# Middle attention in plain fp32: product in two halves of query columns, one copy of the turned probabilities, scores three items ahead

## The chip, the cores and the metric

One NeuronCore of a Trainium2 chip runs one program. The metric is device time in microseconds of one execution; the median of three is given. All times inside the kernel are read from one profiled execution, counted from the start of its span.

## The reference

The model is two blocks on 625 nodes of 512 features. Each block adds to x a message-passing part and an attention part on the normalised x, and then a "ffn" part on the normalised result. This text is about the ffn part of the first block, which is itself an attention with 8 heads of 64:

```
q, k, v  = (x @ wq), (x @ wk), (x @ wv), split in 8 heads of 64
scores   = q @ k.T / sqrt(64)            # 625 x 625 for each head
attn     = softmax(scores)
out      = (attn @ v) of all heads @ wo
```

A small router picks one of three weight sets. Everything is fp32.

## The kernel before

The 625 nodes are T = 5 tiles of P = 125 rows; a row of 625 is padded to NT = 628 and often treated as two halves of HN = 314 columns. TensorE multiplies most operands in a reduced format (fp32r) with a number split in two: ScalarE rounds a value to its upper part (`upper`), another engine subtracts to get the rest (`rest`, VectorE, or `split_weight` for weights), and `product` is three matmuls: upper x upper, upper x rest, rest x upper.

PSUM is used as four slots of two banks. The list UNITS orders all pieces of work that go through a slot; each unit waits in `begin` until the unit that had its slot before is drained. Two counters tell that: units named in BY_SCALAR are drained by ScalarE, the others by VectorE. A unit's result is announced by one count on `filled`. Engines work in their written order, and wait on counts only.

The middle attention is these units: v1 (3 units, 60 matmuls, value rows), then the list ATTENTION of scores, turned probabilities (probT) and products (attn), then proj1. An item is one head and one tile of 125 queries: 40 items. For item i:

- score (TensorE): four matmuls of 314 columns into a row of 625 scores,
- VectorE: negative row maximum, ScalarE: exponential into `prob` (four buffers) with the row sum, VectorE: reciprocal, POOL: multiplication,
- probT (TensorE): five transposes of 125 x 125, which come LAG = 2 items behind the scores. ScalarE copies the upper part of the turned tile into PTh in two instructions (four tiles, then the fifth, which lies in the slot's second bank), VectorE writes the rest into PTl in two.

When a head's five tiles are turned, attn (TensorE) multiplies them with the head's values: 2 halves x 5 tiles x 3 matmuls = 30 matmuls of 314 columns. ScalarE and VectorE split its 64 x 628 result into XTh and XTl for proj1. `attention_steps` writes the order out by hand; around a product the score and the transposes of the next item are drawn together.

All engines follow the same list: `for part, n in ATTENTION` on TensorE and ScalarE, and a loop over items on VectorE, where the maximum of item i is followed by the reciprocal of item i - 1 and the rests of the step before. On ScalarE the upper part of the weight L1_q comes between v1 and the loop. On POOL the split of L1_q comes before the 40 multiplications. SP loads weights in order, each load waiting until its buffer's earlier weight was split.

Matmuls of the attention product show under lines L1612 to L1614 (`product`), rests under L1079, upper parts under L792; L1812 and L1813 are scores, L1833 transposes, L1324 maxima, L937 exponentials, L1329 reciprocals, L729 POOL's multiplications, L684 POOL's weight split, L1338 the rest of four turned tiles, L948 the upper part of four turned tiles.

Of the kernel before, what the change touches and what calls it, by code (L numbers as in the profile page):

```python
# [13 lines left out]
N = 625  # L14
# [61 lines left out]

LAG = 2
UNITS += [("mean", 0), ("hidden", 0), ("logits", 0)] + [(s, i) for s, n in (("xt1", T), ("q1", K), ("k1", K), ("v1", 3)) for i in range(n)]
ITEMS = HEADS * T


def attention_steps(i):


    done = i - LAG
    return (i if i < ITEMS else None, done // T - 1 if done > 0 and done % T == 0 else None,
            done if 0 <= done < ITEMS else None)

ATTENTION = []
for i in range(ITEMS + LAG + 1):
    if attention_steps(i - 1)[1] is None:
        steps = (i, i + 1) if attention_steps(i)[1] is not None else (i,)
        for s, part in enumerate(("score", "attn", "probT")):
            ATTENTION += [(part, attention_steps(n)[s]) for n in steps if attention_steps(n)[s] is not None]
UNITS += ATTENTION
# [6 lines left out]
UNITS += [(s, i) for s, n in (("length", 1), ("xt3", T), ("dist", 1), ("outT", T), ("final", 3)) for i in range(n)]  # L105
BY_SCALAR = {"score", "qT2", "ov1"}

SPLIT = {"xt0", "xwl", "kv0", "ct0", "xt1", "q1", "k1", "v1", "probT", "attn", "xt2", "kv2", "ct2", "xt3", "outT"}

# [14 lines left out]
for n in range(NUMBER[("xwl", 0)], NUMBER[("agg", 2)] + 1):  # L124
    SLOT[UNITS[n]] = 3 - (n - NUMBER[("xwl", 0)]) % 2
for m in range(len(TILES)):
    SLOT[("proj2", m)] = m % 2
# [53 lines left out]
def build(nc, A, out):  # L181
    with ExitStack() as ctx:
# [109 lines left out]
        with ExitStack() as s:  # L292
            queries_both = sb("queries_both", [128, HEADS, NT], F32R, s)
            keys_high = sb("keys_high", [128, HEADS, NT], F32R, s)
            VFh = sb("VFh", [P, T, D], F32R, s)
            VFl = sb("VFl", [P, T, D], F32R, s)
            PTh = sb("PTh", [P, T, NT], F32R, s)
            PTl = sb("PTl", [P, T, NT], F32R, s)
            prob = sb("prob", [P, 4, NT], F32, s)
            keys_low_b = sb("keys_low_b", [128, HEADS // 2, NT], F32R, s)  # L300
# [362 lines left out]
        def _(pool):  # L663
# [120 lines left out]
        def _(act):  # L784
# [139 lines left out]
            weight_upper(WEIGHT["F_o"])  # L924
            for m, tiles in enumerate(TILES):
                u = ("v1", m)
                wait_filled(u)
                upper(u, VFh[:, tiles[0]:tiles[-1] + 1], slot(u)[0:P, 0:len(tiles), :])
            weight_upper(WEIGHT["L1_q"])
            for part, n in ATTENTION:  # L930
                if part == "score":
                    item = n
                    u = ("score", item)
                    act.wait_ge(max_ready, item + 1)
                    if item >= 4:
                        act.wait_ge(filled, NUMBER[("probT", item - 4)] + 1)
                    a.activation(prob[:, item % 4, 0:N], score_row(u)[:, 0:N], ACT.Exp, bias=negmax[:, item:item + 1],  # L937
                                 accum_out=rowsum[:, item:item + 1]).then_inc(drained_s, 1)
                if part == "attn":
                    head = n  # L940
                    u, o = ("attn", head), 64 * (head % 2)
# [102 lines left out]
        def _(dve):  # L1044
# [262 lines left out]
            for f in range(K):  # L1307
# [6 lines left out]
                ins.then_inc(drained_v, 1)  # L1314
            for m, tiles in enumerate(TILES):
                u, j = ("v1", m), slice(tiles[0], tiles[-1] + 1)
                rest(u, VFl[:, j], slot(u)[0:P, 0:len(tiles), :], VFh[:, j])
            v.memset(PTh[:, :, N:NT].bitcast(F32), 0.0)
            v.memset(PTl[:, :, N:NT].bitcast(F32), 0.0).then_inc(pt_padded, 1)
            for i in range(ITEMS + LAG + 2):  # L1320
# [10 lines left out]
                _, head, turned = attention_steps(i - 1)  # L1331
                if head is not None:
                    u, o = ("attn", head), 64 * (head % 2)
                    rest(u, halves(XTl[o:o + 64, head // 2]), slot(u)[o:o + 64, :, 0:HN], halves(XTh[o:o + 64, head // 2]))
                if turned is not None:
                    u, c = ("probT", turned), tile_columns(turned % T)
                    dve.wait_ge(upper_ready, splits(u))
                    v.tensor_tensor(PTl[:, 0:4, c], slot(u)[0:P, 0, 0:4 * P].rearrange("p (k n) -> p k n", k=4),  # L1338
                                    PTh[:, 0:4, c].bitcast(F32), ALU.subtract)
                    rest(u, PTl[:, 4, c], slot(u)[0:P, 1, 0:P], PTh[:, 4, c])  # L1340
            for m, tiles in enumerate(TILES):
# [259 lines left out]
        def _(pe):  # L1601
# [197 lines left out]
            node_columns("k1", WEIGHT["F_k"])  # L1799
            node_rows("v1", WEIGHT["F_v"])  # L1800
            pe.wait_ge(pt_padded, 1)
            for part, n in ATTENTION:
                if part == "score":
                    item = n
                    u, head = ("score", item), item // T
                    begin(u)
                    if item == 0:
                        wait_drained(pe, ("k1", K - 1))
                    c = tile_columns(item % T)
                    for h in range(2):  # L1810
                        keys = slice(h * HN, (h + 1) * HN)
                        mm(score_row(u)[:, keys], queries_both[:, head, c], keys_high[:, head, keys], start=True, stop=False)  # L1812
                        ins = mm(score_row(u)[:, keys], queries_both[:, head, c], keys_low(head)[:, keys], start=False, stop=True)  # L1813
                    finish(ins)
                if part == "attn":
                    head = n
                    u, c = ("attn", head), slice(head // 2 * 128, head // 2 * 128 + 128)
                    begin(u)
                    wait_drained(pe, ("probT", T * head + T - 1))
                    for h in range(2):  # L1820
                        queries = slice(h * HN, (h + 1) * HN)
                        for t in range(T):
                            ins = product(slot(u)[:, h, 0:HN], (VFh[:, t, c], VFl[:, t, c]), (PTh[:, t, queries], PTl[:, t, queries]),
                                          t == 0, t == T - 1)
                    finish(ins)
                if part == "probT":
# [4 lines left out]
                    for t in range(T):  # L1831
                        dst = slot(u)[0:P, t // 4, (t % 4) * P:(t % 4 + 1) * P]
                        ins = nc.tensor.transpose(dst, prob[:, turned % 4, tile_columns(t)], ident[0:P, 0:P])  # L1833
                    finish(ins)
            wait_drained(pe, ("attn", HEADS - 1))
            node_rows("proj1", WEIGHT["F_o"])
# [207 lines left out]
```

## Time and profile before

| | us |
|---|---|
| median of three runs (2522.32 to 2525.54) | 2522.67 |
| profiled execution | 2526.19 |
| its span | 2524.4 |
| PE busy | 2397.8 (95%) |
| PE weight loads | 1997.5 (79%) |
| DVE busy | 1785.0 (71%) |
| ACT busy | 919.9 (36%) |
| POOL busy | 1603.8 (64%) |

PE is TensorE (PEld its weight loads, which run beside the matmuls), DVE is VectorE, ACT is ScalarE, SP the engine that issues most DMAs. A matmul's shown duration includes its flight through the array, so consecutive matmuls overlap in the records; what one costs in a row is the distance between starts. The granted clock is 1.00 at TensorE's full 2.4 GHz, and a stretch at the lower level (1.2 GHz) pulls the mean below it. "[1.08 <-DVE negmax L1324]" behind an instruction is the idle time of its engine before it and what ended it.

Shares over the whole span say little here: from some 860 us on it is the last stage of the second block. The middle attention lies between 392 and 528 us.

### The profile page before, as it was taken

The numbers are of one execution on the slowest core, as the hardware profiler recorded it, in microseconds if no ns is written. First come the engines' busy times: TensorE is split into PE (matmuls) and PEld (weight loads), VectorE is DVE, ScalarE is ACT, GpSimd is POOL, SyncE is SP. The second block draws the span as 40 slices with busy tenths as digits, with TensorE's granted clock in tenths as the row PEclk, the third lists the DMA queues.
The fourth block names the chain that finished last, engine by engine and source line by source line (L and its number), as shares of the span: only waits on it lengthen the run. The fifth ranks groups of instructions, "written<-read, shape, count | busy, mean of one in ns | idle before, by whom it ended". The sixth has DMA issues, their size and how long they took to land.

```text
span 2524.4 us, 34180 instructions
## 1 busy us (share of the span) xinstructions
PE 2397.8 (95%) x11520; PEld 1997.5 (79%) x11520; DVE 1785.0 (71%) x2593; ACT 919.9 (36%) x1124; POOL 1603.8 (64%) x721
## 2 busy tenths in 40 slices
PE   6989978888999799999999999999999999999999
PEld 6878867776899677777777777777777777777777
DVE  8983236647999677777777777777777777777775
ACT  3741226622899523223223223232332332232321
POOL 0023413228888657777777777777777777777773
PEclk9998979989999789999999999999999999999999
DMA  3014120023434102121212121212121212122211
GB/s 79 17 54 156 46 67 18 1 71 74 122 88 117 50 34 95 72 100 66 100 66 100 66 100 66 100 66 100 66 100 66 100 68 98 71 95 77 89 66 38
DMA packets 49888, 190.87 MB, mean 76 GB/s; under 512 B 13301, under 2 KB 17912, under 8 KB 33445
## 3 DMA queue, kind: packets, MB, share of 16 engines
q1 hardware_dynamic: 35728, 177.90, 20.2%
q0 software_dynamic: 13200, 10.75, 2.0%
q10 hardware_dynamic: 900, 1.44, 0.2%
q8 instruction: 36, 0.59, 0.1%
q14 instruction: 24, 0.19, 0.0%
HBM read 177.54 MB, written 12.35 MB: 75 GB/s over the span
## 4 chain that ended last, share of the span: by engine, by line
PE 87%; DVE 8%; ACT 2%; issue 1%; POOL 1%; DMA 0%; SPq 0%; ACTq 0%; DVEq 0%; POOLq 0%
PE PS L1612 25%; PE PS L1614 25%; PE PS L1613 25%; PE PS L1875 4%; PE PS L1876 4%; PE PS L1690 2%; DVE hotS L1106 1%; DVE hotD L1107 1%; DVE negmax L1324 1%; PE PS L1627 1%; DVE XTl L1079 0%; ACT XTh L792 0%; PE PS L1754 0%; DVE PTl L1338 0%; POOL Wl L684 0%
## 5 line engine op out<-in xcount | busy, mean ns | idle before, releaser
L1562 DVE SCALAR_TENSOR_TENSOR XN<-PS,attn,XN 125x512 f32<-125x512 f32 x1083 | 805.6, 749 | 441.0 <-PE PS L1614 432.5
L774 POOL TENSOR_TENSOR OPl<-TS,OPh 128x1024 fp32r<-128x1024 f32 x256 | 676.8, 2644 | 117.3 <-ACT OPh L1016 117.3
L774 POOL TENSOR_TENSOR OPl<-RAW,OPh 128x1024 fp32r<-128x1024 f32 x192 | 554.9, 2890 | 274.7 <-ACT OPh L1016 274.6
L1612 PE MATMUL PS<-OPh,XTh 128*125 128x512 f32 x1280 | 507.1, 396 | 2.0 <-DVE attn L1516 2.0
L1614 PE MATMUL PS<-OPh,XTl 128*125 128x512 f32 x1280 | 505.6, 395 | 0.0
L1613 PE MATMUL PS<-OPl,XTh 128*125 128x512 f32 x1280 | 503.3, 393 | 0.0
L1016 ACT ACTIVATE OPh<-TS 128x1024 fp32r<-128x1024 f32 x256 | 271.8, 1062 | 529.0 <-PE PS L1614 519.0
L1016 ACT ACTIVATE OPh<-RAW 128x1024 fp32r<-128x1024 f32 x192 | 203.9, 1062 | 581.0 <-PE PS L1614 581.0
L1612 PE MATMUL PS<-OPh,Sh 128*125 128x512 f32 x1024 | 404.8, 395 | 4.2 <-DVE XN L1559 4.2
L1614 PE MATMUL PS<-OPh,Sl 128*125 128x512 f32 x1024 | 403.9, 394 | 0.0
L1613 PE MATMUL PS<-OPl,Sh 128*125 128x512 f32 x1024 | 402.6, 393 | 0.0
L1613 PEld LDWEIGHTS PS<-OPl,XTh 128*125 128x125 f32 x1280 | 238.4, 186 | 60.3
L1614 PEld LDWEIGHTS PS<-OPh,XTl 128*125 128x125 f32 x1280 | 237.7, 186 | 61.1
L1612 PEld LDWEIGHTS PS<-OPh,XTh 128*125 128x125 f32 x1280 | 237.3, 185 | 60.1 <-DVE attn L1516 2.2
L1612 PEld LDWEIGHTS PS<-OPh,Sh 128*125 128x125 f32 x1024 | 189.9, 185 | 51.5 <-issue 4.6
L1614 PEld LDWEIGHTS PS<-OPh,Sl 128*125 128x125 f32 x1024 | 190.2, 186 | 48.2
L1613 PEld LDWEIGHTS PS<-OPl,Sh 128*125 128x125 f32 x1024 | 190.4, 186 | 47.8
L684 POOL TENSOR_TENSOR Wl<-Wraw,Wh 128x2048 fp32r<-128x2048 f32 x13 | 65.1, 5009 | 240.5 <-ACT Wh L802 240.4
L1875 PE MATMUL PS<-hotE,msgh 125*128 125x314 f32 x660 | 195.3, 313 | 5.6 <-issue 2.8
L1876 PE MATMUL PS<-hotE,msgl 125*128 125x314 f32 x660 | 192.2, 307 | 0.0
L1875 PEld LDWEIGHTS PS<-hotE,msgh 125*128 125x128 f32 x660 | 124.1, 188 | 10.7 <-issue 4.5
L744 POOL DMA_INDIRECT gatW<-nodes,dstI x90 | 113.3, 1259 | 27.4 <-issue 26.2
(313 smaller groups left out, 3362.4 us busy)
## 6 DMA issues: line engine op xcount, KB each, us to landing
RAW<-in_values SPq DMA_DIRECT2D x64, 2048.0 KB
filters<-filt SPq DMA_DIRECT2D x14, 672.0 KB
fil<-filters SPq DMA_DIRECT2D x11, 840.0 KB
Wraw<-in_ffn SPq DMA_DIRECT2D x4, 1024.0 KB, 5.8
Wraw<-in_L_q SPq DMA_DIRECT2D x2, 1024.0 KB, 5.1
Wraw<-in_L_k SPq DMA_DIRECT2D x2, 1024.0 KB, 8.6
Wraw<-in_L_v SPq DMA_DIRECT2D x2, 1024.0 KB, 8.8
gatW<-nodes,dstI POOLq DMA_INDIRECT x90
```

What stands on the lines that cost most here:

```text
L684: g.tensor_tensor(Wl[SIDE[w]][:], Wraw[SIDE[w]][:], Wh[SIDE[w]][:].bitcast(F32), ALU.subtract).then_inc(w_split, 1)
L744: g.indirect_dma_start(gats[c % RING][:, u, :], None, nodes, bass.IndirectOffsetOnAxis(ap=dstI[:, t:t + 1], axis=0)).then_inc(gathered[c % ...
L774: g.tensor_tensor(OPl[:, j], operand_source(j, parity), OPh[:, j].bitcast(F32), ALU.subtract).then_inc(op_lower, 1)
L1016: a.activation(OPh[:, j], operand_source(j, parity), ACT.Copy).then_inc(op_upper, 1)
L1106: v.tensor_scalar(hotS[:, parity, u, :], iota16[:, 0:N + 1], srcF[:, bass.ds(t, 1)], None, ALU.is_equal)
L1562: v.scalar_tensor_tensor(out=XN[:, t], in0=PS[0:P, bank, :], scalar=w, in1=XN[:, t], op0=ALU.mult, op1=ALU.add).then_inc(v_added, 1)
L1612: mm(dst, lh, rh, start=start, stop=False, skip_group_check=resumed)
L1613: mm(dst, lh, rl, start=False, stop=False, skip_group_check=resumed)
L1614: return mm(dst, ll, rh, start=False, stop=stop, skip_group_check=resumed)
L1690: ins = mm(PS[0:P, count_bank(n), 0:HALF], hotS[:, parity, u, s * P:(s + 1) * P], hotD[:, parity, u, 0:HALF], start=(c == m * COUNT_CHUNKS ...
L1875: mm(dst, msgh[:, q, u, c_], hot, start=(first and u == 0), stop=False)
L1876: ins = mm(dst, msgl[:, q, u, c_], hot, start=False, stop=(last and u == EB - 1))
```

## The change

- The attention product takes plain fp32 operands (VF, PT) instead of two fp32r parts each: one matmul call per tile instead of three. The values and the turned probabilities have no rest any more; VectorE's instructions for them go.
- It is done in two halves of 314 query columns, each a unit of its own: the first half after the head's fourth item is turned, waiting for the third; the second after the next head's first item is turned, waiting for the fifth.
- ScalarE copies a turned item whole, 5 x 125 columns in one instruction, and drains v1 and probT alone.
- LAG is 3: item i - 3 is turned after score i. v1's three units each come ahead of scores 0 to 2 instead of ahead of the loop.
- Scores alternate between two slots, turned items and products between the other two.
- The split of L1_q moves behind the loop, on ScalarE and on POOL.

```diff
-LAG = 2
-UNITS += [...] + [(s, i) for s, n in (("xt1", T), ("q1", K), ("k1", K), ("v1", 3)) for i in range(n)]
+LAG = 3
+UNITS += [...] + [(s, i) for s, n in (("xt1", T), ("q1", K), ("k1", K)) for i in range(n)]
...
+def attention_step(i):
+    turned = i - LAG
+    parts = []
+    if i < len(TILES):
+        parts.append(("v1", i))
+    if i < ITEMS:
+        parts.append(("score", i))
+    if 0 <= turned < ITEMS:
+        parts.append(("probT", turned))
+    if turned > 0 and turned % T == T - 2:
+        parts.append(("attn", turned // T * 2))
+    if turned > 0 and turned % T == 0:
+        parts.append(("attn", turned // T * 2 - 1))
+    return parts
+
+ATTENTION = [part for i in range(ATTENTION_STEPS) for part in attention_step(i)]
...
-BY_SCALAR = {"score", "qT2", "ov1"}
+BY_SCALAR = {"score", "v1", "probT", "qT2", "ov1"}
...
+TURNED_OR_ATTN = [u for u in ATTENTION if u[0] in ("probT", "attn")]
+for n in range(ITEMS):
+    SLOT[("score", n)] = SLOT[("score", 0)] ^ (n % 2 * 2)
+for n, u in enumerate(TURNED_OR_ATTN):
+    SLOT[u] = SLOT[("score", 0)] ^ (1 + n % 2 * 2)
...
+        def turned_tiles(unit):
+            return slot(unit)[0:P].rearrange("p b (t n) -> p (b t) n", n=128)[:, 0:T, 0:P]
... (POOL)
-            split_weight(WEIGHT["L1_q"])
 
             for i in range(ITEMS):
                 pool.wait_ge(rinv_ready, i + 1)
                 g.tensor_scalar(prob[:, i % 4, 0:N], ...).then_inc(prob_ready, 1)
 
+            split_weight(WEIGHT["L1_q"])
... (ScalarE, in the loop over ATTENTION)
+                if part == "v1":
+                    u, tiles = ("v1", n), TILES[n]
+                    wait_filled(u)
+                    a.activation(VF[:, tiles[0]:tiles[-1] + 1], slot(u)[0:P, 0:len(tiles), :], ACT.Copy).then_inc(drained_s, 1)
                 if part == "attn":
-                    upper(u, halves(XTh[o:o + 64, head // 2]), slot(u)[o:o + 64, :, 0:HN])
+                    upper(u, halves(XTh[o:o + 64, head // 2])[:, h], slot(u)[o:o + 64, 0, 0:HN])
                 if part == "probT":
                     wait_filled(u)
-                    a.activation(PTh[:, 0:4, c], slot(u)[0:P, 0, 0:4 * P].rearrange("p (k n) -> p k n", k=4), ACT.Copy)
-                    upper(u, PTh[:, 4, c], slot(u)[0:P, 1, 0:P])
+                    if turned == 0:
+                        act.wait_ge(pt_padded, 1)
+                    a.activation(PT[:, :, c], turned_tiles(u), ACT.Copy).then_inc(drained_s, 1)
+            weight_upper(WEIGHT["L1_q"])
... (VectorE: the rests of v1 and probT go; the attn rest is per half)
-                if turned is not None:
-                    v.tensor_tensor(PTl[:, 0:4, c], ..., PTh[:, 0:4, c].bitcast(F32), ALU.subtract)
-                    rest(u, PTl[:, 4, c], slot(u)[0:P, 1, 0:P], PTh[:, 4, c])
+                for part, n in attention_step(i - 1) if i else ():
+                    if part == "attn":
+                        rest(u, halves(XTl[o:o + 64, head // 2])[:, h], slot(u)[o:o + 64, 0, 0:HN], halves(XTh[o:o + 64, head // 2])[:, h])
... (TensorE)
-            node_rows("v1", WEIGHT["F_v"])
-            pe.wait_ge(pt_padded, 1)
             for part, n in ATTENTION:
                 if part == "score":
-                    if item == 0:
-                        wait_drained(pe, ("k1", K - 1))
+                    if item % (2 * T) == 0:
+                        wait_drained(pe, ("k1", head // 2))
+                if part == "v1":
+                    row_unit("v1", WEIGHT["F_v"], n, (XTh, XTl), None, None)
                 if part == "attn":
-                    wait_drained(pe, ("probT", T * head + T - 1))
-                    for h in range(2):
-                        for t in range(T):
-                            ins = product(slot(u)[:, h, 0:HN], (VFh[:, t, c], VFl[:, t, c]), (PTh[:, t, queries], PTl[:, t, queries]), ...)
+                    if n == 0:
+                        pe.wait_ge(pt_padded, 1)
+                    wait_drained(pe, ("probT", T * head + (T - 1 if h else 2)))
+                    for t in range(T):
+                        ins = mm(slot(u)[:, 0, 0:HN], VF[:, t, c], PT[:, t, queries], start=t == 0, stop=t == T - 1)
```

## Rows read from the trace of the kernel before

**Rows 1.** Busy by stage: us, PE, PEld, DVE, ACT, POOL; clock, DMA, GB/s.
```profile
450.00:500.00 50.00, 42.37 (x281) 37.57 (x279) 30.91 (x74) 29.85 (x76) 14.02 (x18) 1.00 0.00 1
...
845.50:848.20 2.70, 2.49 (x16) 1.72 (x16) 0.56 (x2) 1.23 (x2) 1.63 (x1) 1.00 0.45 115
```

**Rows 2.** Chain of waits, 407 to 528: start us, us, what.
```profile
424.95 0.38 PE PS L1612
...
519.51 0.60 PE PS L1612
...
526.01 0.70 ACT XTh L792
...
527.60 0.49 PE PS L1612
```

**Rows 3.** Timeline, two heads: start, us, engine, line, out<-in, xcount [idle <-releaser].
```profile
442.94 1.25 PE L1833 MATMUL PS<-ident,prob 125*125 125x125 f32 x10
443.14 0.69 ACT L792 ACTIVATE XTh<-PS 64x628 fp32r<-64x628 f32 x1 [3.16 <-PE PS L1614]
443.86 0.59 ACT L948 ACTIVATE PTh<-PS 125x500 fp32r<-125x500 f32 x1
...
445.50 0.80 DVE L1324 TENSOR_REDUCE negmax<-PS 125x1 f32<-125x625 f32 x1
...
446.33 0.78 ACT L937 ACTIVATE prob<-PS,negmax 125x625 f32<-125x625 f32 x1 [1.08 <-DVE negmax L1324]
...
447.11 0.58 ACT L948 ACTIVATE PTh<-PS 125x500 fp32r<-125x500 f32 x1
...
447.57 0.28 ACT L792 ACTIVATE PTh<-PS 125x125 fp32r<-125x125 f32 x1
...
451.21 0.78 ACT L937 ACTIVATE prob<-PS,negmax 125x625 f32<-125x625 f32 x1
...
451.89 0.19 ACT L937 ACTIVATION_READ_ACCUMULATOR prob<-PS,negmax 125x1 f32 x1
...
452.22 0.38 PE L1612 MATMUL PS<-PTh,VFh 125*128 125x314 f32 x1 [0.87 <-ACT prob L937]
...
456.66 1.25 PE L1833 MATMUL PS<-ident,prob 125*125 125x125 f32 x10
```

**Rows 4.** Timeline from v1's first matmul to the first transposes.
```profile
391.93 0.39 PE L1612 MATMUL PS<-Wh,XTh 128*125 128x512 f32 x1
...
405.65 0.40 PE L1614 MATMUL PS<-Wh,XTl 128*125 128x512 f32 x1
...
407.51 0.41 PE L1812 MATMUL PS<-keys_high,queries_both 128*125 128x314 f32 x1 [1.46 <-DVE PTl L1319]
...
408.20 0.31 PE L1812 MATMUL PS<-keys_high,queries_both 128*125 128x314 f32 x1
...
408.40 1.52 DVE L1324 TENSOR_REDUCE negmax<-PS 125x1 f32<-125x625 f32 x2 [0.94 <-PE PS L1813]
...
408.56 4.52 POOL L684 TENSOR_TENSOR Wl<-Wraw,Wh 128x2048 fp32r<-128x2048 f32 x1 [6.99 <-ACT Wh L802]
...
414.12 1.08 PE L1833 MATMUL PS<-ident,prob 125*125 125x125 f32 x5 [4.61 <-POOL prob L729]
```

**Rows 5.** Plain fp32 matmuls: L1754's weight loads by form, then timeline.
```profile
L1754 PEld LDWEIGHTS PS<-VA,KE 125*128 125x128 f32 x40 | 4.5, 191 | 1.4 <-DVE VA L1222 1.4
...
303.20 4.71 PE L1754 MATMUL PS<-VA,KE 125*128 125x130 f32 x40 [0.98 <-DVE VA L1222]
...
845.58 0.53 PE L1884 MATMUL PS<-aggT,out_s 64*128 64x314 f32 x1 [1.62 <-DVE aggT L1467]
...
845.94 0.42 PE L1884 MATMUL PS<-aggT,out_s 64*128 64x314 f32 x1
...
846.48 0.42 PE L1884 MATMUL PS<-aggT,out_s 64*128 64x314 f32 x1
```

**Rows 6.** Groups by line and form, 407.3 to 526: busy us, mean ns.
```profile
L1338 DVE TENSOR_TENSOR PTl<-PS,PTh 125x500 fp32r<-125x500 f32 x40 | 26.8, 669 | 1.3 <-ACT PTh L792 1.2
```

More of the change, by code:

```diff
@@ L75 @@
 UNITS += [(s + "0", i) for s, i in CONTEXT_AND_ROWS]
-LAG = 2
-UNITS += [("mean", 0), ("hidden", 0), ("logits", 0)] + [(s, i) for s, n in (("xt1", T), ("q1", K), ("k1", K), ("v1", 3)) for i in range(n)]
+LAG = 3
+UNITS += [("mean", 0), ("hidden", 0), ("logits", 0)] + [(s, i) for s, n in (("xt1", T), ("q1", K), ("k1", K)) for i in range(n)]
 ITEMS = HEADS * T
[L82 to L97, printed above, removed]
+ATTENTION_STEPS = ITEMS + LAG + 1
+def attention_step(i):
[13 more added lines that the diff above has]
+ATTENTION = [part for i in range(ATTENTION_STEPS) for part in attention_step(i)]
 UNITS += ATTENTION
@@ L105 @@
 UNITS += [(s, i) for s, n in (("length", 1), ("xt3", T), ("dist", 1), ("outT", T), ("final", 3)) for i in range(n)]
-BY_SCALAR = {"score", "qT2", "ov1"}
-SPLIT = {"xt0", "xwl", "kv0", "ct0", "xt1", "q1", "k1", "v1", "probT", "attn", "xt2", "kv2", "ct2", "xt3", "outT"}
+BY_SCALAR = {"score", "v1", "probT", "qT2", "ov1"}
+SPLIT = {"xt0", "xwl", "kv0", "ct0", "xt1", "q1", "k1", "attn", "xt2", "kv2", "ct2", "xt3", "outT"}
 WEIGHTS = [("L0_gnn_W_l", ("xwl", 2)), ("L0_q", ("q0", K - 1)), ("L0_gnn_W_r", ("xwr", 2)),
@@ L294, in build @@
             keys_high = sb("keys_high", [128, HEADS, NT], F32R, s)
[L295 to L298, printed above, removed]
+            VF = sb("VF", [P, T, D], F32, s)
+            PT = sb("PT", [P, T, NT], F32, s)
+            sb("below_prob", [P, T, D + NT], F32, s)
             prob = sb("prob", [P, 4, NT], F32, s)
@@ L924, in _ @@
             weight_upper(WEIGHT["F_o"])
[L925 to L929, printed above, removed]
             for part, n in ATTENTION:
@@ L938, in _ @@
                                  accum_out=rowsum[:, item:item + 1]).then_inc(drained_s, 1)
+                if part == "v1":
+                    u, tiles = ("v1", n), TILES[n]
+                    wait_filled(u)
+                    a.activation(VF[:, tiles[0]:tiles[-1] + 1], slot(u)[0:P, 0:len(tiles), :], ACT.Copy).then_inc(drained_s, 1)
                 if part == "attn":
-                    head = n
-                    u, o = ("attn", head), 64 * (head % 2)
+                    head, h = n // 2, n % 2
+                    u, o = ("attn", n), 64 * (head % 2)
                     wait_filled(u)
-                    upper(u, halves(XTh[o:o + 64, head // 2]), slot(u)[o:o + 64, :, 0:HN])
+                    upper(u, halves(XTh[o:o + 64, head // 2])[:, h], slot(u)[o:o + 64, 0, 0:HN])
                 if part == "probT":
@@ L1314, in _ @@
                 ins.then_inc(drained_v, 1)
[L1315 to L1320, printed above, removed]
+            v.memset(PT[:, :, N:NT], 0.0).then_inc(pt_padded, 1)
+            for i in range(ATTENTION_STEPS + 1):
                 if i < ITEMS:
@@ L1329, in _ @@
                     v.reciprocal(rinv[:, n:n + 1], rowsum[:, n:n + 1]).then_inc(rinv_ready, 1)
[L1331 to L1334, printed above, removed]
-                if turned is not None:
[L1336 to L1339, printed above, removed]
-                    rest(u, PTl[:, 4, c], slot(u)[0:P, 1, 0:P], PTh[:, 4, c])
+                for part, n in attention_step(i - 1) if i else ():
+                    u = (part, n)
+                    if part == "attn":
+                        head, h = n // 2, n % 2
+                        o = 64 * (head % 2)
+                        rest(u, halves(XTl[o:o + 64, head // 2])[:, h], slot(u)[o:o + 64, 0, 0:HN], halves(XTh[o:o + 64, head // 2])[:, h])
             for m, tiles in enumerate(TILES):
@@ L1814, in _ @@
                     finish(ins)
+                if part == "v1":
+                    row_unit("v1", WEIGHT["F_v"], n, (XTh, XTl), None, None)
                 if part == "attn":
-                    head = n
-                    u, c = ("attn", head), slice(head // 2 * 128, head // 2 * 128 + 128)
+                    head, h = n // 2, n % 2
+                    u, c, queries = ("attn", n), slice(head // 2 * 128, head // 2 * 128 + 128), slice(h * HN, (h + 1) * HN)
                     begin(u)
-                    wait_drained(pe, ("probT", T * head + T - 1))
-                    for h in range(2):
-                        queries = slice(h * HN, (h + 1) * HN)
-                        for t in range(T):
-                            ins = product(slot(u)[:, h, 0:HN], (VFh[:, t, c], VFl[:, t, c]), (PTh[:, t, queries], PTl[:, t, queries]),
-                                          t == 0, t == T - 1)
+                    if n == 0:
[3 more added lines that the diff above has]
+                        ins = mm(slot(u)[:, 0, 0:HN], VF[:, t, c], PT[:, t, queries], start=t == 0, stop=t == T - 1)
                     finish(ins)
@@ L1831, in _ @@
                     for t in range(T):
-                        dst = slot(u)[0:P, t // 4, (t % 4) * P:(t % 4 + 1) * P]
+                        dst = turned_tiles(u)[:, t]
                         ins = nc.tensor.transpose(dst, prob[:, turned % 4, tile_columns(t)], ident[0:P, 0:P])
                     finish(ins)
-            wait_drained(pe, ("attn", HEADS - 1))
+            wait_drained(pe, ("attn", 2 * HEADS - 1))
             node_rows("proj1", WEIGHT["F_o"])
```

## The prediction

> **What bounds the kernel now.** I read the page first: TensorE is busy nearly all of the span and carries the chain that ended last. Then I cut the middle attention out with busy times by stage, read its chain of waits, and laid one head out in the timeline. In the middle of the stage PE is busy 42.4 of 50 us at a granted clock of 1.00 [rows 1], so some 15% of this stage is waiting. The chain of waits and the timeline give its rhythm [rows 2, 3]: the first attention product (head 0) starts at 424.95, that of head 2 at 452.22, that of head 7 at 519.51, and the next stage (proj1) at 527.60. A period is thus 27.27 / 2 = 13.64 us; by it head 6 starts at 506.8, so the last period is 12.7, and the end is 8.09.
>
> One head [rows 3]: PE runs the head's 30 attention matmuls from 452.22 to 456.66 (4.44 us) and then has scores and transposes until the next product, some 9 us apart, for about 6 us of work. Before a product it waits for an exponential to give back its slot of PSUM. Ahead of the loop is a larger hole [rows 4]: v1's last matmul starts at 405.65, the first score at 407.51, and the first transposes only at 414.12, held 4.61 us by POOL: POOL's first probabilities stand behind a 4.52 us weight split that began at 408.56.
>
> So the stage is bound by chains between engines, and its start by an order on POOL. I therefore don't price the change by busy time, but follow the new order of each engine.
>
> **Prices.** A score is four matmuls: PE goes on after 0.69 us (407.51 to 408.20, where the next score begins), and VectorE's maximum can start 0.89 after the first one (407.51 to 408.40) [rows 4]. From maximum to exponential 0.83, from exponential to the next copy 0.78 [rows 3]; an item's five transposes hold PE for 0.52 (ten take 1.25, of which the last one's flight, some 0.2, overlaps what follows) [rows 3].
>
> The plain fp32 product is not in this loop before. The trace has it elsewhere [rows 5]: L1754 issues 20 such products and shows 40 records, so two records each. At 314 columns, the width needed here, L1884's records stand 0.27 apart (845.94 to 846.48, two steps) after a first step of 0.36, at a clock of 1.00 [rows 1]. Half a head is 5 products, 10 records: 0.36 + 9 x 0.265 = 2.75 us until PE is free, results 0.16 later. Bounds: 2.65 if the first step is not longer, 4.6 if each record also shows its weight load of 0.19. L1754 has records 0.11 apart (4.71 us for 40) beside loads of 0.19, so loads are hidden; I take 2.75. A head's product thus grows from 4.44 to 5.50.
>
> ScalarE's copy of 625 turned columns in one instruction: 500 take 0.58 and 125 take 0.28 now [rows 3]; 628 columns over two banks take 0.69 [rows 3]. I take 0.69. When can the next activation start behind it? Behind the 628 column copy over two banks 0.72 after its start, behind the 500 column copy in one bank 0.46, which is 0.12 less than its duration [rows 3]. The bounds are 0.57 and 0.72; the new copy covers two banks like the former, so 0.70. The Trainium skill (ScalarE: Activation LUTs, section "What ACT_TABLE_LOAD costs") says that activations in a row overlap by about 93 ns; one of the two rows shows that and the other doesn't, and by the rule the saving below would be some 0.7 us larger. From ScalarE's end to PE's start 0.14 (the read of the sum ends 452.08, PE starts 452.22) [rows 3].
>
> **The new head.** PE's step is now score i, transposes of item i-3, and at two of five steps half a product. ScalarE's step is exponential i, then copy i-3, in that order and without overtaking: a product that waits for copy i-3 also waits for exponential i, whose score PE issues only after the product before. That is a loop. Count from the moment PE is free of a first half:
> - Score, maximum, exponential, copy of the head's fifth item, start of the second half: 0.89 + 0.83 + 0.78 + 0.69 + 0.14 = 3.33. PE has two scores and two sets of transposes meanwhile, 4 x about 0.6 = 2.42, so it waits 0.9. The second set needs the slot that VectorE's rest of the first half frees: maximum at 0.89, rest near 1.7 to 2.2, transposes done by 2.8, so this comes in time.
> - Second half, 2.75.
> - Score, maximum, exponential, copy, exponential, copy, start of the next first half: 0.89 + 0.83 + 0.78 + 0.70 + 0.78 + 0.69 + 0.14 = 4.81; PE's work in it is 3.63.
> - First half, 2.75.
>
> Sum 13.64, against 13.64 now: the waits that go (low parts on VectorE, 40 passes of 0.67 [rows 6] and 40 shorter ones) are paid by 1.06 more matmul time and by ScalarE's order. With the copies overlapping it is 13.52, without the longer first step 13.44. Per head the change is worth nothing, to first order.
>
> **The start.** PE begins v1 at 391.93 in both; its 60 matmuls stand 0.2325 apart (13.72 us for 59 steps) [rows 4]. Now a score follows each of v1's three units, so the maxima, exponentials and POOL's first multiplications lie under v1's matmuls; the weight split of L1_q on POOL comes after the loop. v1 and three scores end PE at 391.93 + 13.95 + 3 x 0.69 = 407.9. Score 3 and transposes 0 follow at once, to 409.1. Score 4 waits for exponential 2 (score 2 begun at 407.2, maximum 408.1, exponential 408.9, slot back about 409.9, which is 1.0 after its start, as from 451.21 to 452.22 [rows 3]). From there steps of ScalarE: exponential 4 at 411.6, copies 1 and 2 begun at 412.4 and 413.9, and the first half starts at 413.9 + 0.69 + 0.14 = 414.7. That is 10.25 before 424.95.
>
> If v1's scores hid nothing, the removed split alone would still give about 4.5 of this; if the loop ran without ScalarE's waits, four steps of 1.21 behind 407.9, it would be 12.2.
>
> **The end.** The last period loses one exponential (no score 40): 2.75 + 3.33 + 2.75 + 4.03 = 12.86, against 12.73. After the last first half come transposes 39 (0.8 to their result), copy 0.69 and 0.14: 1.65; then 2.75, 0.2 to ScalarE, and the drain. The drain is 1.59 now (526.01 to 527.60) [rows 2] for twice the columns; bounds 0.8 and 1.6, taken 1.1. Sum 2.75 + 1.65 + 2.75 + 0.2 + 1.1 = 8.45, against 8.09.
>
> **Moved work.** L1_q's high part on ScalarE and its split on POOL (4.52) run after the loop, beside proj1's 60 matmuls (14 us at the same 0.2325). Their output is needed only after proj1, a layer norm and the transposes xt2. SP's later loads wait for proj1's results anyway. Cost nothing; without that cover, the split's 4.5 and ScalarE's copy before it. The other edits (score 0 waits for one k1 unit and no longer for the padding, which the first copy and product wait for instead) sit on VectorE work that ends ahead of its first maximum: nothing. Everything after proj1 starts from proj1's result, so it moves as a block.
>
> **Sum.** 10.25 + 6 x 0.00 - 0.13 - 0.36 = 9.8 us earlier. The profiled execution took 2526.19 (span 2524.4), so it would take 2516.4; it lies 3.5 above the median shown, 2522.67, and from that the forecast is 2512.9.
>
> **Rivals.**
> - *Slower: the fp32 products show their weight loads.* Each of 160 records then costs 0.19 more: 30.4 us, time 2543.3. It decides from 9.8 / 160 = 0.061 on, a record of 0.33. For it: no row has 125 x 128 weights and 314 columns together. Against it: L1754's spacing. With it goes the same loss by clock: PE now waits before each of 16 products and could fall to the lower of its two levels, 1.2 GHz, which doubles every record (+42). The stage now has waits of the same size at 1.00 [rows 1]. Together 0.07.
> - *The end runs at the low clock.* In the last head now the first matmul takes 0.60 instead of 0.38 [rows 2, 3], after waits that grow when scores run out. If both last halves do this, they lose 5.3: 2518.2, a gain of 4.5, too little to tell. A steady head longer by 0.7 would do the same. 0.14.
> - *PE becomes the bound.* Without ScalarE's loop a head is 5 x 1.21 + 5.50 = 11.55; seven periods save 14.7 more: 2498.2. For it: ScalarE's own work is only five steps of 1.48 and two half copies. Against it: its order is written out and the waits are counts, so nothing overtakes. 0.05.
>
> **How the numbers follow.** The forecast has 0.74. What a measurement here can tell from no change is about 0.2%, 5 us. Faster: forecast and the PE bound, 0.79; within 0.2%: 0.14; slower: 0.07. The forecast's own range is 2509.5 (overlap, short first steps, quick drain) to 2515 (0.3 more per head); the runs before spread over 3.2. With the end at the low clock inside, 2507 to 2519.
>
> **What would show it.** First product near 414.7, first transposes near 408.5, no POOL wait there. Periods near 13.6 with ScalarE's copy as releaser of the products and PE idle about 2 us per head. 160 records of the product 0.265 apart, copies of 0.69. proj1 near 517.8. VectorE's busy time down by some 40 us without a gain per head. Wrong: periods under 13.2 or over 14, records over 0.3, or an L1_q split that holds q2.

## The result and the profile after

The changed kernel takes 2511.48 us (median of 5 runs, 2508.59 to 2512.43) against 2522.67 before: a ratio of 0.9952, 95% interval 0.9939 to 0.9966, so 8.6 to 15.4 us faster. The forecast was 2512.9, a gain of 9.8.

The page of the changed kernel, its first lines (busy us, share of the span, instructions):

```profile
span 2509.4 us, 33924 instructions
...
PE 2393.9 (95%) x11440; PEld 1986.1 (79%) x11440; DVE 1751.9 (70%) x2517; ACT 917.0 (37%) x1092; POOL 1607.4 (64%) x721
```

VectorE has lost 33 us of work; the 4 that TensorE lost lie outside the stage (in it, it is busy 109.1 us before and 109.5 after). The profiled execution took 2511.34. Medians of single kernels differ by a few us for reasons outside the change: v1's first matmul starts anywhere between 386.8 and 392.8 in the profiles of this study. So I compare the stage itself, from v1's first matmul to proj1's first matmul. Before it takes 527.60 - 391.93 = 135.67 [rows 2, 4].

The start of the stage after, from the timeline (start, us, engine, line, xcount, idle before and its releaser):

```profile
390.83 0.39 PE L1617 MATMUL PS<-Wh,XTh 128*125 128x512 f32 x1
...
396.38 0.30 PE L1815 MATMUL PS<-keys_high,queries_both 128*125 128x314 f32 x1
...
407.05 0.71 PE L1837 MATMUL PS<-ident,prob 125*125 125x125 f32 x5
...
413.10 0.77 PE L1828 MATMUL PS<-PT,VF 125*128 125x314 f32 x2 [0.62 <-ACT PT L961]
...
514.82 4.63 POOL L696 TENSOR_TENSOR Wl<-Wraw,Wh 128x2048 fp32r<-128x2048 f32 x1 [9.89 <-ACT Wh L814]
```

The first score comes right behind v1's first unit. The first transposes start 16.2 us behind v1's start, with no wait, where they stood 22.2 behind it and waited for POOL [rows 4]; the first product (L1828) starts 22.27 behind it, before 33.02. POOL's split of L1_q now begins at 514.82, beside proj1.

One head in the middle, from the same view; L961 is the new copy, L944 the exponential, L1828 a half product, L1815 a score, L1333 the maximum:

```profile
450.66 0.68 ACT L961 ACTIVATE PT<-PS 125x625 f32<-125x625 f32 x1
...
451.24 0.78 ACT L944 ACTIVATE prob<-PS,negmax 125x625 f32<-125x625 f32 x1
...
452.83 2.88 PE L1828 MATMUL PS<-PT,VF 125*128 125x314 f32 x10 [0.55 <-ACT PT L961]
...
455.32 0.55 PE L1815 MATMUL PS<-keys_high,queries_both 128*125 128x314 f32 x1
...
456.34 0.81 DVE L1333 TENSOR_REDUCE negmax<-PS 125x1 f32<-125x625 f32 x1 [3.68 <-PE PS L1816]
...
457.18 0.78 ACT L944 ACTIVATE prob<-PS,negmax 125x625 f32<-125x625 f32 x1 [1.00 <-DVE negmax L1333]
...
457.95 0.68 ACT L961 ACTIVATE PT<-PS 125x625 f32<-125x625 f32 x1
...
458.78 2.88 PE L1828 MATMUL PS<-PT,VF 125*128 125x314 f32 x10 [0.18 <-ACT PT L961]
```

This is the loop of the prediction in eight lines: product, score, maximum, exponential, copy, product. The product waits for ScalarE's copy, and the copy stands behind the exponential of a score that came after the product before. Where [rows 3] had the product wait for an exponential's slot, it now waits for a copy.

The chain of waits at the end of the stage (start, us, what):

```profile
492.69 2.88 PE PS L1828 x10
...
509.46 2.90 PE PS L1828 x10
...
512.37 0.44 ACT XTh L804
...
512.83 0.50 DVE XTl L1092
...
513.38 0.49 PE PS L1617
```

From the first product of head 0 to that of head 6 are 492.69 - 413.10 = 79.59 us, 13.27 a head instead of 13.64 [rows 2, 3]. proj1 starts at 513.38. The stage takes 122.55, 13.1 less than before. What follows moved as a block: from proj1's start to the end of the span are 1996.8 us before and 1996.0 after.

Busy by stage (us, PE, PEld, DVE, ACT, POOL, granted clock, DMA, GB/s):

```profile
413.10:492.69 79.59, 71.47 (x390) 57.51 (x391) 31.53 (x72) 47.66 (x103) 23.53 (x31) 1.00 0.00 1
450.00:500.00 50.00, 44.61 (x243) 35.82 (x243) 20.07 (x46) 31.32 (x67) 15.79 (x20) 1.00 0.01 1
505.00:513.40 8.40, 6.49 (x29) 4.47 (x27) 0.98 (x2) 2.83 (x6) 0.00 (x0) 1.00 0.00 0
```

In the 50 us of [rows 1] VectorE's work fell by a third and TensorE's rose from 42.4 to 44.6, for almost the same number of heads. The clock stays at its upper level, also in the end.

### The profile page after: what moved, and what is told of

Its sections match the earlier page's. It is cut to its first block, busy times and chain, and to the rows that moved or that the text cites. A ratio compares the mean times of both kernels' runs of the same rounds, so it can differ in the third digit from the quotient of the medians.

```text
span 2509.4 us, 33924 instructions
## 1 busy us (share of the span) xinstructions
PE 2393.9 (95%) x11440; PEld 1986.1 (79%) x11440; DVE 1751.9 (70%) x2517; ACT 917.0 (37%) x1092; POOL 1607.4 (64%) x721
## 3 DMA queue, kind: packets, MB, share of 16 engines
q0 software_dynamic: 13200, 10.75, 2.1%
## 4 chain that ended last, share of the span: by engine, by line
PE 88%; DVE 8%; ACT 2%; issue 1%; DMA 0%; POOL 0%; SPq 0%; DVEq 0%; ACTq 0%; POOLq 0%
PE PS L1617 25%; PE PS L1619 24%; PE PS L1618 24%; PE PS L1879 4%; PE PS L1880 4%; PE PS L1695 2%; PE PS L1828 2%; DVE hotS L1119 1%; DVE hotD L1120 1%; DVE negmax L1333 1%; ACT PT L961 1%; DVE XN L1083 0%; PE PS L1632 0%; PE PS L1759 0%; ACT prob L944 0%
```

## The experiments

All runs in one table; the stage, the period (a sixth of the distance from head 0's first product to head 6's) and the first product's distance from v1's start are from the profiles, the ratio is to the kernel before on the same chip.

| run | stage | period | first product | median | ratio (interval) |
|---|---|---|---|---|---|
| before | 135.67 | 13.64 | 33.02 | 2522.67 | |
| changed | 122.55 | 13.27 | 22.27 | 2511.48 | 0.9952 (0.9939 to 0.9966) |
| e1 split back | 130.59 | 13.27 | 30.27 | 2518.66 | 0.9981 (0.9971 to 0.9991) |
| e2 v1 ahead | 124.64 | 13.28 | 24.31 | 2515.08 | 0.9966 (0.9954 to 0.9977) |
| e8 before, split late | 131.80 | 13.63 | 29.21 | 2519.35 | 0.9985 (0.9976 to 0.9994) |
| e5 product in fp32r | 92.22 | 9.45 | 22.29 | 2480.58 | 0.9834 (0.9819 to 0.9849) |
| e12 three passes | 152.09 | 17.30 | 24.39 | 2539.90 | 1.0062 (1.0045 to 1.0078) |
| e7 whole product | 139.30 | 15.36 | 24.97 | 2526.07 | 1.0008 (0.9998 to 1.0018) |
| e6 two copies | 123.83 | 13.42 | 22.41 | 2512.21 | 0.9956 (0.9942 to 0.9970) |
| e3 two items ahead | 123.18 | 13.35 | 21.69 | 2511.00 | 0.9950 (0.9936 to 0.9963) |
| e4 transposes first | 129.54 | 14.27 | 22.27 | 2518.23 | 0.9981 (0.9972 to 0.9990) |
| e9 and rest first | 115.26 | 12.22 | 22.27 | 2504.09 | 0.9920 (0.9906 to 0.9933) |
| e10 and four ahead | 110.45 | 11.55 | 22.29 | 2500.66 | 0.9910 (0.9893 to 0.9926) |
| e11 e10 in fp32r | 92.35 | 9.51 | 22.29 | 2480.70 | 0.9823 (0.9807 to 0.9839) |

### Where the start's gain comes from

**e1**, the split of L1_q again ahead of POOL's multiplications:

```diff
 # POOL
+            split_weight(WEIGHT["L1_q"])
             for i in range(ITEMS):
...
-            split_weight(WEIGHT["L1_q"])
 # ScalarE: weight_upper(WEIGHT["L1_q"]) right behind v1's third copy, not behind the loop
```

> The changed kernel with one edit undone: L1_q's split stands again ahead of POOL's 40 multiplications (ScalarE's upper part right behind v1's third unit). Yardstick: from v1's first matmul to proj1's first matmul, 135.7 us before and 122.6 after in the profiles. Theory (the start is worth 10.7, and POOL's order is about half of it): ScalarE's upper part of L1_q ends near 408.6, the split near 413.1, the first transposes start near 414.0 instead of 407.1 and the first product near 418.4 instead of 413.1. Stage 127.9, whole kernel about 5.3 us above the changed one (near 2516.8). Rival (the start's gain is v1 lying over the first scores, and the split no longer matters): under 1 us, 2512.

The stage grew by 8.0, not 5.3. The timeline of this run shows the place, the busy times by stage what was missing in the sum:

```profile
407.28 4.49 POOL L696 TENSOR_TENSOR Wl<-Wraw,Wh 128x2048 fp32r<-128x2048 f32 x1 [8.11 <-ACT Wh L814]
...
412.81 1.38 PE L1838 MATMUL PS<-ident,prob 125*125 125x125 f32 x5 [6.88 <-POOL prob L741]
```

```profile
412.80:420.00 7.20, 7.04 (x33) 6.89 (x34) 2.60 (x6) 3.60 (x7) 2.98 (x4) 0.60 0.00 1
```

The first transposes start 7.0 later than in the changed kernel, as expected (23.26 against 16.22 behind v1's start). But TensorE had been idle for 6.88 us before them, and up to the first product the granted clock is 0.60: matmuls run mostly at the lower level of 1.2 GHz, and TensorE is busy 7.04 of the 7.20 us. From first transposes to first product it takes 7.01 instead of 6.05, so the 8.0 are 7.0 of waiting and 1.0 of low clock. The rival (under 1 us) is out.

**e2**, v1 ahead of the whole loop again, the split left late:

```diff
-    if i < len(TILES):
-        parts.append(("v1", i))
...
-ATTENTION = [part for i in range(ATTENTION_STEPS) for part in attention_step(i)]
+ATTENTION = [("v1", m) for m in range(len(TILES))] + [part for i in range(ATTENTION_STEPS) for part in attention_step(i)]
```

> The changed kernel with the other half of the start undone: v1's three units again ahead of the whole loop, the split left late. Theory: the first scores' chains (maximum, exponential, sum, reciprocal, multiplication) no longer lie under v1. Scores 0 and 1 start at v1's end, score 2 waits for exponential 0, and the first product comes some 2 us later than in the changed kernel (near 415). Stage 124.5, kernel about 2513.4. Rival (the order of v1 is the whole gain of the start): +6 or more, 2517.5.

The first product is 2.0 later and the stage 2.1 longer, as expected. Interleaving v1 is the small half.

**e8**, the late split alone, in the kernel before:

```diff
-            split_weight(WEIGHT["L1_q"])
             for i in range(ITEMS):
...
+            split_weight(WEIGHT["L1_q"])
 # ScalarE: weight_upper(WEIGHT["L1_q"]) behind the loop over ATTENTION
```

> The kernel before with one part of the change alone: L1_q's split behind POOL's 40 multiplications and ScalarE's upper part behind the loop. Theory: the first transposes start near 411.3 instead of 414.1, since the first probability then waits only for its own chain behind v1; 2.8 us less, perhaps 1 more where the low clock of 414 to 418 goes; kernel 2519 to 2520, so this edit alone is a quarter of the gain and needs v1's new order to be worth more. Rival (the split is the whole start): 9 to 10 less, near 2513.

The first transposes start 19.41 behind v1's start instead of 22.19: 2.78 less. The stage is 3.9 shorter; the further 1.1 lies where the clock was low. From the first transposes to the first product, the kernel before and this run show (us, PE, PEld, DVE, ACT, POOL, granted clock, DMA, GB/s):

```profile
414.10:425.00 10.90, 9.05 (x50) 7.88 (x50) 8.37 (x21) 7.68 (x20) 4.59 (x6) 0.84 0.00 1
409.00:419.00 10.00, 7.42 (x49) 6.26 (x50) 8.32 (x21) 8.47 (x22) 4.79 (x7) 1.00 0.00 1
```

So one edit is worth 3.9 in the old order and 8.0 in the new one. In the old order other waits stand behind it: TensorE still waits 1.83 for POOL before the first transposes of this run, and 0.95 for an exponential before its first product. Which of the other edits took these away was not separated, and v1's interleaving was not tried in the old order.

### What the plain fp32 product costs and what it saves

**e5**, the product's operands rounded to fp32r, one matmul a tile:

```diff
-            VF = sb("VF", [P, T, D], F32, s)
-            PT = sb("PT", [P, T, NT], F32, s)
+            VF = sb("VF", [P, T, D], F32R, s)
+            PT = sb("PT", [P, T, NT], F32R, s)
```

> The changed kernel with the attention product's operands rounded to fp32r, one matmul of 314 columns for each tile instead of a plain fp32 one: 80 records 0.145 apart instead of 160 about 0.265 apart; the rounding is the part of the computation that changes. It measures what the plain fp32 product costs in place. Theory (a head is one closed loop in which the product is paid in full): half a product falls from about 2.6 to 0.75, 16 halves, so 29 us less, period near 9.5, kernel near 2482; 22 less if a probability on POOL or ScalarE's own work becomes late. Rival (the product lies beside ScalarE's work, ScalarE sets the period): 8 us less or under.

The stage is 30.3 shorter, the period 9.45 as expected: 30.3 / 16 = 1.9 for each half product. Half a product is now

```profile
449.20 0.96 PE L1828 MATMUL PS<-PT,VF 125*128 125x314 f32 x5 [0.49 <-ACT PT L961]
```

five records in place of ten, each of them shorter. The product is paid in full, because it is a link of the loop. The rival, ScalarE setting the period, is out at this length of product.

**e12**, the new order with the old product: three fp32r passes and VectorE's rests, each turned item's in one instruction:

```diff
+                    if part == "probT":
...
+                        rest(u, PTl[:, :, c], turned_tiles(u), PTh[:, :, c])
...
-                        ins = mm(slot(u)[:, 0, 0:HN], VF[:, t, c], PT[:, t, queries], ...)
+                        ins = product(slot(u)[:, 0, 0:HN], (VFh[:, t, c], VFl[:, t, c]), (PTh[:, t, queries], PTl[:, t, queries]), ...)
```

> The changed kernel's order (halves, one copy, three items ahead, v1 between the scores, late split) with the old product: three fp32r passes, and for them VectorE's rests of the values and of each turned item (one instruction). It undoes the plain fp32 alone. Theory: half a product is 0.3 shorter (15 matmuls 0.145 apart), but the turned items' slots and the products now wait for VectorE's rests, which stand behind the maxima: product to product near 5.7 and 7.4 plus the products, period 17.5, 34 us slower than the changed kernel, near 2545. Rival (the rests lie beside TensorE's work): faster by 16 x 0.3 = 5, near 2506.

29.5 us more in the stage, period 17.30 (17.5 expected). Its waits (who waited for whom, total us, times, longest) between 440 and 470 us name the reason:

```profile
PE PS L1845 <- DVE PTl L1093: 7.9, 6, 1.7
PE PS L1625 <- DVE PTl L1093: 2.8, 3, 1.2
```

Transposes and products wait for the rests (PTl), which stand behind a maximum on VectorE. So the plain fp32 product, dearer by about 0.5 us a half than three short passes (3.51 from its start to the next maximum, 452.83 to 456.34 above, against 3.03 here, 447.66 to 450.69), buys a loop without VectorE's second visit. In the order of the kernel before, which drew two items together around a product, that visit costs less (period 13.64). Two combinations were not tried: the plain fp32 product alone in the old order, and three passes in the new order with VectorE's rests ahead of its maxima. So it is shown that the plain product pays in this order, not that it would in any.

### The other parts of the change

**e7**, a head's product in one piece, behind its fifth copy:

```diff
+    if turned > 0 and turned % T == 0:
+        parts.append(("attn", turned // T - 1))
     if 0 <= turned < ITEMS:
         parts.append(("probT", turned))
-    if turned > 0 and turned % T == T - 2:
-        parts.append(("attn", turned // T * 2))
-    if turned > 0 and turned % T == 0:
-        parts.append(("attn", turned // T * 2 - 1))
...
```

> The changed kernel with the plain fp32 product of a head in one piece again (20 records, behind the fifth copy and ahead of the next head's first transposes). Theory: one product of 5.3 and one wait of score, maximum and four steps of ScalarE, about 8.0; period 13.2 against 13.27, so the halves as such are worth nothing per head; the first product waits for two more copies, the end is longer by up to half a product less what the start of it saves: 0 to 4 us slower, near 2512.5. Rival (the halves are what lets the new product pay): a head longer by half a product, 2.6, so 20 us slower.

This expectation failed: the period is 15.36, not 13.2, and the whole change's gain is gone (ratio 1.0008). The timeline behind a product (448.37 is where TensorE is free again):

```profile
448.37 0.71 PE L1837 MATMUL PS<-ident,prob 125*125 125x125 f32 x5
...
450.48 0.79 DVE L1090 TENSOR_TENSOR XTl<-PS,XTh 64x628 fp32r<-64x628 f32 x1
...
451.32 0.81 PE L1837 MATMUL PS<-ident,prob 125*125 125x125 f32 x5 [1.67 <-DVE XTl L1090]
...
452.17 0.70 ACT L959 ACTIVATE PT<-PS 125x625 f32<-125x625 f32 x1 [0.77 <-PE PS L1837]
```

The second transposes need the product's slot, whose rest on VectorE stands behind the first maximum and takes 0.79 for the whole product. TensorE waits 1.67, and ScalarE, on which all further copies depend, waits too. I had counted ScalarE's steps only. Two of the six periods are longer still (16.37 and 16.15 against 14.87 to 15.03), and in these two the granted clock is below 1.00:

```profile
426.70:443.00 16.30, 13.17 (x65) 11.00 (x66) 5.30 (x11) 7.90 (x17) 3.88 (x6) 0.90 0.00 0
443.00:457.90 14.90, 11.91 (x66) 9.62 (x66) 5.10 (x11) 7.76 (x17) 3.97 (x6) 1.00 0.00 1
487.80:504.00 16.20, 13.19 (x66) 11.12 (x66) 5.30 (x11) 8.03 (x17) 4.02 (x6) 0.89 0.00 1
```

The halves are therefore worth 2.1 us a head, of which about 1.6 are seen at full clock (14.9 against 13.27). The wait for the slot is shown; that ScalarE's idle time during the longer product adds to it is my reading, not separated.

**e6**, two copies of a turned item (500 and 125 columns) instead of one:

> The changed kernel with ScalarE copying a turned item in two instructions again (500 and 125 columns). Theory: three copies of each head stand in the loop; the pair holds ScalarE some 0.18 longer ahead of an exponential and ends 0.05 later ahead of a product, 0.28 a head: period 13.55, kernel 2.5 us above the changed one (2514). Rival (copies are covered, the product alone counts): no difference.

Half of it: period 13.42, 0.15 more. ScalarE's rows:

```profile
453.17 0.58 ACT L961 ACTIVATE PT<-PS 125x500 f32<-125x500 f32 x1
453.63 0.28 ACT L962 ACTIVATE PT<-PS 125x125 f32<-125x125 f32 x1
453.79 0.80 ACT L944 ACTIVATE prob<-PS,negmax 125x625 f32<-125x625 f32 x1
```

The pair holds ScalarE for 0.62; the single copy holds it for 0.58 (450.66 to 451.24 above). I had taken 0.78 for the pair from a place in the kernel before (447.11 to 447.89) where the exponential waited for its maximum, which ran there from 447.05 to 447.85. The pair also ends 0.74 behind its start and the single copy 0.69, which counts twice a head, ahead of each half product: 0.04 + 2 x 0.05 = 0.14 of the 0.15. In the median the two can't be told apart.

**e3**, scores two items ahead (`LAG = 2`, nothing else):

> The changed kernel with scores two items ahead instead of three. Theory (the loop is product, score, maximum, exponential, copy; the probability that is turned was ready long before): the period stays at 13.3 within 0.2, start and end move by at most 1 to 2 us; kernel within 2 us of 2511.5. Rival (the third item ahead hides POOL's chain): each head longer by the wait for a probability, 0.8 or more, 6 us and more slower.

Period 13.35, stage 0.6 longer, median 0.5 shorter: no difference that can be told. The third item ahead brings nothing in this order.

### Cutting the loop

**e4**, transposes ahead of the score on TensorE and ScalarE:

```diff
+    if 0 <= turned < ITEMS:
+        parts.append(("probT", turned))
     if i < ITEMS:
         parts.append(("score", i))
-    if 0 <= turned < ITEMS:
-        parts.append(("probT", turned))
```

> The changed kernel with the transposes of item i-3 ahead of score i, on TensorE and ScalarE alike, so that a copy no longer stands behind the exponential of its step. A look at ScalarE alone (rival) says that the loop through the exponential is cut, period near 11.8, 12 us faster, 2499. Theory: VectorE's order takes its place. The second transposes behind a product need the slot that VectorE's rest of that product frees, and that rest stands behind the step's maximum, whose score now comes 0.5 later: product to product 4.0 and 5.2 instead of 3.3 and 4.7 plus the product, period near 14.4, 9 us slower than the changed kernel, 2520.

7.0 slower in the stage, period 14.27 (14.4 expected), where ScalarE's order alone would have promised 12 us less. The timeline shows the new link:

```profile
441.05 0.71 PE L1837 MATMUL PS<-ident,prob 125*125 125x125 f32 x5
...
443.16 0.46 DVE L1092 TENSOR_TENSOR XTl<-PS,XTh 64x314 fp32r<-64x314 f32 x1
443.67 0.81 PE L1837 MATMUL PS<-ident,prob 125*125 125x125 f32 x5 [1.34 <-DVE XTl L1092]
```

**e9**, in addition the rest ahead of the maximum on VectorE (the loop over a step's products moved above the `if i < ITEMS` of its loop):

> Transposes ahead of the score, as in the run before, and on VectorE the rest of a product ahead of the step's maximum. Theory: with VectorE's order out of the way the waits for ScalarE shrink: product to product 2.4 and 4.5 plus the products, limited by POOL's probability for the fourth item of a head; period near 12.2, 8 to 9 us faster than the changed kernel, near 2503. Rival (VectorE's rest wasn't what held the run before): no better than that run.

Period 12.22, stage 115.26. The only wait of TensorE's matmuls between 440 and 470 is now for POOL, as expected:

```profile
PE PS L1837 <- POOL prob L740: 1.4, 2, 0.8
```

**e10**, in addition four items ahead (`LAG = 4`):

> Transposes ahead of the score and VectorE's rest ahead of the maximum, as in the run that had both (period 12.2), and scores four items ahead. Theory: there the fourth item's probability on POOL was the late one (ready 3.3 behind a product, needed at 2.4), and with a fourth item ahead it is ready: the longer wait falls from 4.5 to 3.9, period near 11.6, about 5 us faster than that run, near 2499. Rival (something else holds the longer wait): no change within 2 us.

Period 11.55, stage 110.45; between 450 and 480 us TensorE has no gap:

```profile
450.00:480.00 30.00, 30.00 (x173) 24.86 (x173) 14.72 (x32) 20.49 (x45) 10.18 (x13) 1.00 0.00 1
```

This kernel beats both, with the same arithmetic as the changed one: 23.2 us less than the kernel before in the medians, 25.2 in the stage.

**e11**, e10 with the product rounded to fp32r:

> The run before with the product rounded to fp32r, one pass (that is the part of the computation that changes). Theory: the product falls by 1.9 a half, until ScalarE's own work becomes the bound: five exponentials and copies of about 1.4 and two half copies, 8.0 to 8.3 a head; kernel near 2470. Rival (product paid in full again): period 7.85, 2467; rival (little left to gain, ScalarE's waits for scores stay): period 9.4 as with the fp32r product alone, 2480.

My theory failed here and the second rival came in: period 9.51, the same as with the rounded product in the changed kernel's order (9.45). Between 440 and 470 us neither TensorE nor ScalarE is without gaps:

```profile
440.00:470.00 30.00, 25.85 (x177) 22.63 (x176) 17.05 (x38) 25.39 (x54) 12.58 (x16) 1.00 0.01 2
```

The waits in that stretch are for slots that VectorE's rests and ScalarE's copies free. Which of the two would give way first wasn't tried. e5 and e11 are the fastest kernels of the study, some 43 us below the kernel before, but they keep fewer bits of values and probabilities than the change meant to.

## Why the prediction was right, and where it wasn't

- **The fp32 price.** Forecast: two records a product, ten for half a product, 0.265 apart, TensorE free after 2.75, weight loads hidden. The trace has 160 records; ten take 2.88 with a last flight of 0.43, so 0.27 apart. The next score's first matmul starts 2.49 behind the product's start, and the maximum 3.49 to 3.51 behind it (452.83 to 456.34), where the terms 2.75 + 0.89 gave 3.64. TensorE goes on 0.26 earlier than I had, and the score then takes 0.13 longer: 0.13 to 0.15 too much for each half. The rival of exposed loads (a record of 0.33 or more) is out.
- **The copy.** 0.69 forecast, 0.69 measured as the mean of 40. The next activation starts 0.58 behind it (450.66 to 451.24), not 0.70: the bound of the one-bank copy, 0.57, was the right one and I took the other. In every other head it starts 0.66 behind (457.95 to 458.61), because the exponential there still waits for its maximum; on average the term was 0.08 too large. The Trainium skill's rule (ScalarE: Activation LUTs, section "What ACT_TABLE_LOAD costs": activations in a row overlap by about 93 ns) agrees with 0.68 less 0.58 here; by it the forecast saving would have been 0.7 larger.
- **The loop.** Its links and their order are as forecast, and e4, e9 and e10 moved it as its terms said, within 0.15 us a head; e7 and e11 did not. Its size was 13.64 and is 13.27 (single periods 13.21 to 13.32, just above the 13.2 below which I would have called it wrong). The two terms above account for the difference, and with six periods it makes 2.2 of the 3.3 us by which the stage gained more than forecast. "Per head the change is worth nothing" was off by these 0.37. Instead of about 2 us TensorE idles (79.59 - 71.47) / 6 = 1.35 a head. VectorE's rest "comes in time" only just: behind each half product in the middle of the stage the second transposes wait 0.22 to 0.36 for it, and the next product then still waits for the copy. In e4 and e7 this link becomes the late one.
- **The start.** 10.25 forecast, 33.02 - 22.27 = 10.75 measured, the first product 22.8 behind v1 against 22.3. The place was right, a remark on the weights of the causes was not: I said that the removed split alone, with nothing hidden by v1's scores, would give about 4.5 of it. Alone in the old order it gives 3.8 (33.02 - 29.21), but in the new order with v1 ahead of the loop (e2) 33.02 - 24.31 = 8.7 are still there. So v1's interleaving is worth 2.0 there, and not the rest of 5.75 that my remark left for it. I also left out of the account that the halves bring the first product forward by themselves: it waits for three copies instead of five, and with the whole product (e7) it starts 24.97 behind v1, 2.7 later. Undone one at a time, the three cost 8.0, 2.0 and 2.7, more than the 10.75 together, so they don't simply add up.
- **The end.** Forecast 12.86 + 8.45, measured 12.47 (492.69 to 505.16, where the last first half begins) and 8.22 (505.16 to 513.38). The rival with the low clock in the end did not come: the granted clock is 1.00 there.
- **VectorE.** Some 40 us less work forecast. The instructions of the stage last 92.1 us together before and 52.5 after, 39.6 less; the 33 of the page count overlapping instructions once. It gains nothing per head by itself, as forecast.
- **Moved work.** L1_q's split runs from 514.82 beside proj1, and nothing behind proj1 changed its length. Cost nothing, as forecast.
- **The sum.** 9.8 forecast for the stage, 13.1 in the profile: 10.75 at the start, 2.2 in the six periods, 0.1 at the end, where the forecast had 10.25, 0 and -0.5. All three errors go the same way. The medians moved by 11.2 (8.6 to 15.4); that they lie nearer to the forecast than the stage does is luck. The rival that TensorE becomes the bound did not come: it is busy 44.6 of 50 us. Its price of 11.55 a head is what e10 reached by changing the orders that the rival had against it; the hit to the second digit is luck too, as the two halves take 2.71 and 2.64 there instead of 2.75 each, and the five steps 6.2 instead of 6.05.

## What to carry to other kernels

When engines work in written orders and hand each other small pieces, write down the closed loop (who waits for whom until the first engine is reached again), price each link by start-to-start distances, and only then ask what an edit is worth: a dearer instruction can pay if it takes a visit to another engine out, and an order that is cheaper on one engine can lose if it delays another engine's release, as e4 did, and as e7's larger result did. An edit that removes a wait is worth what stands next behind it, so it can be worth twice as much in one order as in another. A wait of several us cost TensorE twice here, once as idle time and once in the clock behind it: 4.61 us before with 0.84 up to the first product, 6.88 in e1 with 0.60.

## What was not expected of the hardware

Behind 6.88 us without a matmul (e1) the granted clock was 0.60 up to the first product. In two periods of e7, in which TensorE waited 1.82 us behind a product, it was 0.90 and 0.89:

```profile
435.10 0.96 PE L1837 MATMUL PS<-ident,prob 125*125 125x125 f32 x5 [1.82 <-DVE XTl L1090]
```

The same wait of 1.82 at 466.34 in e7, its waits of 1.67, and one of 1.83 in e8 left the clock at 1.00, so the length of the wait alone did not decide it. The changed kernel, whose longest waits in the loop are under 1 us, stays at 1.00. ScalarE's next activation overlaps a copy over two banks (125 x 625: next start 0.58 behind the start of a copy of 0.68), though the 64 x 628 copy in [rows 3] shows none.
